# Projections by turns in two PSUM places, copied out between statistics and normalisation, in the first stage of an attention and mixture-of-experts block

**Profile.** The page is one execution under the profiler, slowest core; times in us unless marked ns, Lnnn a source line. Parts: engine busy times, 40 slices in busy tenths (PEclk is TensorE's granted clock), DMA queues, the critical chain, the costliest instruction groups (busy, mean ns, idle before and its releaser), DMA issues.

```text
span 1832.1 us, 30715 instructions
## 1 busy us (share of the span) xinstructions
PE 1652.5 (90%) x9092; PEld 750.2 (41%) x9092; DVE 1494.4 (82%) x4205; ACT 1442.9 (79%) x2787; POOL 1116.8 (61%) x1009
## 2 busy tenths in 40 slices
PE   7994898999889999999898999999989999998998
PEld 6731222222222222222222222222222599997887
DVE  6892577989789899988997889989889588866777
ACT  5693898989789899989997989989889787743332
POOL 3207067767677667767776767767676534365555
PEclk9997899999899999999999999999999999998999
DMA  5623011111111111111111111111221266532333
GB/s 192 250 72 109 9 47 41 48 44 41 44 47 44 50 41 48 50 43 50 42 43 42 49 40 49 49 42 50 65 67 38 61 205 193 159 124 81 107 110 103
DMA packets 80073, 136.87 MB, mean 75 GB/s; under 512 B 22336, under 2 KB 46528, under 8 KB 79936
## 3 DMA queue, kind: packets, MB, share of 16 engines
q0 software_dynamic: 31744, 69.27, 12.8%
q1 hardware_dynamic: 48192, 65.91, 10.8%
HBM read 95.24 MB, written 39.85 MB: 74 GB/s over the span
## 4 chain that ended last, share of the span: by engine, by line
ACT 43%; PE 35%; issue 8%; another core or an unknown queue 5%; DVE 2%; DMA 1%; SPq 0%; ACTq 0%; DVEq 0%
ACT arena L1077 24%; ACT arena L1125 17%; PE ps L891 15%; PE ps L929 14%; PE ps L903 5%; DVE hTs_low L1678 1%; PE ps L946 1%; DMA arena<-slot_inputs 1%; ACT arena L1129 1%; DVE arena L1702 0%; ACT ps L1112 0%; ACT hTe_high L1202 0%; DVE arena L1696 0%; ACT xstage L1237 0%
## 5 line engine op out<-in xcount | busy, mean ns | idle before, releaser
L725 POOL DMA_INDIRECT arena<-kv_rows,gidx x800 | 897.0, 1121 | 500.9 <-issue 220.8
L891 PE MATMUL ps<-arena,w2t 128*64 128x512 f32 x4096 | 977.3, 605 | 100.3 <-ACT arena L1125 59.0
L1125 ACT ACTIVATE arena<-ps,b 128x1024 f32<-128x1024 f32 x512 | 638.2, 1251 | 164.8 <-remote 109.9
L891 PEld LDWEIGHTS ps<-arena,w2t 128*64 128x64 f32 x4096 | 295.1, 138 | 774.0 <-issue 734.8
L1322 DVE TENSOR_SCALAR arena<-arena 128x256 f32<-128x256 f32 x1184 | 368.2, 369 | 121.2 <-remote 86.2
L1322 DVE TENSOR_SCALAR arena<-h_now 128x256 f32<-128x256 f32 x1184 | 372.8, 372 | 73.9 <-PE ps L891 37.6
L1077 ACT ACTIVATE arena<-ps,h_now 128x256 f32<-128x256 f32 x864 | 381.2, 636 | 0.0
L1077 ACT ACTIVATE arena<-ps,arena 128x256 f32<-128x256 f32 x756 | 334.1, 637 | 0.0
L903 PE MATMUL ps<-arena,w3win 128*32 128x512 f32 x2048 | 248.3, 603 | 35.4 <-ACT arena L1125 30.3
L903 PEld LDWEIGHTS ps<-arena,w3win 128*32 128x32 f32 x2048 | 53.6, 109 | 221.3 <-issue 122.0
L1496 DVE TENSOR_TENSOR arena<-arena 128x1152 f32<-128x1152 f32 (+4 forms) x160 | 100.8, 630 | 0.3
(11 more groups left out here) (157 smaller groups left out, 2106.3 us busy)
## 6 DMA issues: line engine op xcount, KB each, us to landing
arena<-kv_rows,gidx POOLq DMA_INDIRECT x800
slot_inputs<-arena SPq DMA_DIRECT2D x16, 640.0 KB, 3.8
arena<-slot_inputs SPq DMA_DIRECT2D x40, 256.0 KB
slot_outputs<-arena SPq DMA_DIRECT2D x40, 256.0 KB
arena<-in_L_attn_x_dram SPq DMA_DIRECT2D x16, 256.0 KB, 2.9
xn_rows<-arena SPq DMA_DIRECT2D x16, 256.0 KB, 3.8
arena<-in_L_attn_x_dram SPq DMA_DIRECT2D x8, 512.0 KB
arena<-xn_rows SPq DMA_DIRECT2D x8, 512.0 KB
```

The lines of the kernel that those rows point to most:

```text
L725: pool.indirect_dma_start(out=kvg[:, h, r, :], out_offset=None, in_=kv_dram, in_offset=bass.IndirectOffsetOnAxis(ap=gidx[:, h, r:r + 1], a ...
L891: last = nc.tensor.matmul(ps_l2(n)[v * G2:(v + 1) * G2, u, :], w2t[:, :], r1[:, n % R1, 4 * u + 2 * v:4 * u + 2 * v + 2, :], start=True, s ...
L1125: nc.scalar.activation(r2[:, n % R2, :].rearrange("p (u n) -> p u n", u=2), ps_l2(n), ACT.Relu, bias=b2[:, 0:1]).then_inc(r2_done, 1)
```

**Old kernel.**

- median of 3 runs: 1828.71 us (1817.86 to 1838.06)
- the profiled execution: its own time: 1833.82 us
- the profiled execution: its span: 1832.1 us
- TensorE (PE) busy over the span: 1652.5 us (90%)
- VectorE (DVE) busy: 1494.4 us (82%)
- ScalarE (ACT) busy: 1442.9 us (79%)
- 40 to 60 us, in the first stage: PE, DVE, ACT, POOL busy: 18.02, 16.60, 12.96, 5.45 us of 20
- the same stretch: granted TensorE clock, DMA share: 1.00, 0.70

**Reference program.**

```python
def reference(x, ...):
    xn = layernorm(x)                                  # first norm; kept, router and experts read it
    x = x + attention(xn, ...) + ffn(xn, ...)
    return x

def attention(x, ...):
    xn = (x - mean(x)) * rsqrt(var(x) + 1e-5) * gamma + beta      # second norm
    h = einsum('bsd,fd->bsf', xn, W1)
    pair = relu(h[:, :, None, :] - h[:, None, :, :] + b1)
    pair = relu(einsum('bijf,gf->bijg', pair, W2) + b2)
    sim = einsum('bijg,og->bijo', pair, W3)[..., 0] + b3[0]
    ...                                                # the 25 largest of each row of sim, diagonal set to 0
    qkv = einsum('bsd,ed->bse', xn, Wqkv) + bqkv
    ...                                                # 32 heads, softmax over the chosen 25
    return x + out

def ffn(x, ...):
    logits = einsum('td,de->te', x, router)            # 8 experts, 2 per token
    ...
    return routed + shared
```

**Patch.**

`ps_qkv` has two banks, 3 and 5, used by even and odd batches; the loops of TensorE and VectorE do two batches per iteration, with the first turn of TensorE ahead of the loop. `project(b)` waits for the copies of batch b - 2 instead of b - 1. VectorE copies the projections of b - 1 between the statistics and the normalisations of turn b. ScalarE's second copy of the transposed tokens (`xT1`) goes behind its second norm (`xn2T`). Two waits of VectorE's statistics stand by themselves (`wait_alone`: the wait, then an increment of a semaphore of its own).

```diff
-        ps_qkv = ps[:, 3, :].rearrange("p (h n) -> p h n", h=HALVES)
+        ps_qkv = [ps[:, bank, :].rearrange("p (h n) -> p h n", h=HALVES) for bank in (3, 5)]
...
-            def project(b):
+            def project(b, i, first=False):
...
-                pe.wait_ge(qkv_saved, START + b * 2)
+                if not first:
+
+                    pe.wait_ge(qkv_saved, b * 2 + (START - 2))
                 for h in range(HALVES):
                     for c in range(DC):
-                        last = nc.tensor.matmul(ps_qkv[:, h, 0:3 * KD], xn2T[:, c, h * P:(h + 1) * P], wqkvt[:, c, :],
+                        last = nc.tensor.matmul(ps_qkv[i][:, h, 0:3 * KD], xn2T[:, c, h * P:(h + 1) * P], wqkvt[:, c, :],
                                                 start=(c == 0), stop=(c == DC - 1))
...
-            with pe.Fori(0, NB - 1) as b:
+            def first_turn(b, i, first=False):
                 transpose_first(b + 1)
                 transpose_second(b)
                 router_logits(b + 1)
-                project(b)
+                project(b, i, first)
+
+            first_turn(0, 0, True)
+            with pe.Fori(0, NB // 2 - 1) as pair:
+                first_turn(pair * 2 + 1, 1)
+                first_turn(pair * 2 + 2, 0)
             transpose_second(NB - 1)
-            project(NB - 1)
+            project(NB - 1, 1)
...
                 nc.scalar.activation(xT1s, ps_t1, ACT.Copy).then_inc(xT1s_ready, 1)
+
+            def keep_tokens(b):
+
                 nc.scalar.activation(xT1[:, :, ds(b * S, S)], ps_t1, ACT.Copy).then_inc(xT1_kept, 1)
...
-            def keep_second(b, ahead=0):
+            def keep_second(b, ahead=0, tokens=None):
...
                     nc.scalar.activation(xn2T[:, c, :], ps_t2[:, c, :], ACT.Identity, scale=gamma[:, c:c + 1],
                                          bias=beta[:, c:c + 1]).then_inc(xn2T_ready, 1)
+                if tokens is not None:
+                    keep_tokens(tokens)
...
             keep_first(0)
+            keep_tokens(0)
...
-                keep_second(b)
+                keep_second(b, 0, b + 1)
...
-                    dve.wait_ge(ln_step[r], START + b * LN[r])
                     if r:
-                        dve.wait_ge(ln_step[0], START + (b + 1) * LN[0])
+                        dve.wait_ge(ln_step[r], START + b * LN[r])
+                        wait_alone(dve, "dve", ln_step[0], START + (b + 1) * LN[0])
+                    else:
+                        wait_alone(dve, "dve", ln_step[r], START + b * LN[r])
...
-            def save_projections(b):
+            def save_projections(b, i):
                 dve.wait_ge(qkv_ready, START + b + 1)
...
-            def both_layernorms(b):
+            def both_layernorms(b, i=None):
                 dve.wait_ge(x_loaded, b * 16 + 32)
                 statistics((b + 1, 0), (b, 1))
+                if i is not None:
+                    save_projections(b - 1, i)
                 normalize(b + 1, 0)
                 normalize(b, 1)
                 save_logits(b)
...
-            with dve.Fori(1, NB - 1) as b:
-                both_layernorms(b)
-                save_projections(b - 1)
+            with dve.Fori(0, NB // 2 - 1) as pair:
+                both_layernorms(pair * 2 + 1, 0)
+                both_layernorms(pair * 2 + 2, 1)
             statistics((NB - 1, 1))
             normalize(NB - 1, 1)
             save_logits(NB - 1)
-            save_projections(NB - 2)
+            save_projections(NB - 2, 0)
             rows_ahead()
-            save_projections(NB - 1)
+            save_projections(NB - 1, 1)
```

More of the change, by code:

```diff
@@ L1299, in save_logits @@
                 nc.vector.tensor_copy(logits[:, ds(b * HALVES, HALVES), :], ps_logit).then_inc(logits_saved, 1)
-            def save_projections(b):
+            def save_projections(b, i):
                 dve.wait_ge(qkv_ready, START + b + 1)
-                nc.vector.tensor_tensor(qao[:, ds(b * HALVES, HALVES), :], ps_qkv[:, :, 0:KD],
+                nc.vector.tensor_tensor(qao[:, ds(b * HALVES, HALVES), :], ps_qkv[i][:, :, 0:KD],
                                         bqkv[:, 0:KD].unsqueeze(1).to_broadcast([P, HALVES, KD]), ALU.add).then_inc(qkv_saved, 1)
                 dve.wait_ge(kv_stored, START + b * 16)
-                nc.vector.tensor_tensor(kvs, ps_qkv[:, :, KD:3 * KD],
+                nc.vector.tensor_tensor(kvs, ps_qkv[i][:, :, KD:3 * KD],
                                         bqkv[:, KD:3 * KD].unsqueeze(1).to_broadcast([P, HALVES, 2 * KD]), ALU.add)\
```

**Outcome.** The kernel now needs 2.0% more time.

The changed kernel takes 1864.55 us (median of 10 runs, 1854.56 to 1882.21) against 1829.3 us before (10 runs beside them): ratio 1.0204, 95% interval 1.0163 to 1.0245. It is slower: the medians lie 35 us apart, the ratio comes to 37 us. The forecast was 1848 us, range 1838 to 1860. The profiled execution took 1875.67 us, against 1833.82 us before. Ratios leave out an execution that is more than 1.5% above the fastest of its kernel, which here is one alone, of the changed kernel run once more.

What follows compares the result with a forecast made beforehand. The prediction took the first stage's 5.14 us ring to become a serial chain of 6.37 to 6.65 us; 1.23 to 1.51 us more over fourteen turns adds 17 to 21 us, about 19, giving 1848 us, range 1838 to 1860.

Steps and rivals of the forecast that it cites:

- the chain: First stage: transpositions, second norm, projection, copy, normalisation run serially; turn 6.37 to 6.65 us against 5.14 us.
- the sum: First-stage turn: 60.99 - 55.74 + 0.53 + 0.87 = 6.65 us, or 6.37 us with all of ScalarE's gain.
- a ring of TensorE, ScalarE and VectorE: First stage: three engines work in a ring, 5.14 us from one turn's first transposition to the next.
- the lower end of the forecast: First stage: 1.23 us more per turn, of a forecast 1.23 to 1.51 us.
- ScalarE's new order: First stage: moving the tokens' copy behind ScalarE's second norm gives at most 0.28 us per turn.
- the durations in the sum: First stage: TensorE's times taken from the trace before, such as the projection's 1.46 us, ending at 60.99 us.
- later stages only start later: Behind the first stage: later stages start later by the same amount and are otherwise untouched.
- The way to the other side: First stage: were the projection there in time, the copy would fill VectorE's 0.58 us; some 7 us shorter, 1821 us.

**Why the prediction was wrong: the chain was right, the clock was not in the sum.**

The main cause of the loss is the order on VectorE. The copy of a projection, moved ahead of the first normalisation, waits for a projection that TensorE has only finished at the end of its turn; the next turn's first transposition needs that normalisation. With only this copy put back behind the normalisations, and the rest of the change kept, the kernel took 0.9978 of the time before (0.9952 to 1.0004), against 1.0204 (1.0163 to 1.0245) for the whole change. The wait costs twice: it makes each turn longer, about 19 us in the stage, and TensorE, idle in it, falls to the lower clock level in parts of the stage, about 23 us.

**What bounds the stage: right.** The prediction read a ring of TensorE, ScalarE and VectorE with a turn of 5.14 us, little room on TensorE, and 0.58 us in each turn in which VectorE waits for GpSimd. A copy that waits for nothing, put into that gap, shortened the turn to 4.84 us.

**The serial chain: right, and near in size.** The prediction said that the normalisation would stand behind a copy that waits for the projection, and forecast turns of 6.37 to 6.65 us, 17 to 21 us more in fourteen turns. At full clock the changed kernel's turns are 6.32 to 6.49 us. With the gap in TensorE's work filled by transpositions that nothing reads, which keeps the chain and holds the clock at 1.00 behind the first turn, fourteen turns took 93.1 us against 74.4 us before: 18.7 us. Of these 2.5 us are the first turn's, which runs at the low level in each kernel (10.09 us here, 9.77 in the changed kernel, 7.56 before); the other thirteen grew by 1.24 us each, the lower end of the forecast. Inside the sum two small terms were off in opposite directions. The hand-over from the projection's end to the copy, 69.24 - 69.08 = 0.16 us, was left out. ScalarE's new order was bounded at 0.28 us; from the first transposition to the projection's end it is 5.25 us with the copy moved alone and 4.92 us with the whole change, 0.33 us less, and nearly all of it stands ahead of ScalarE's second norm (it starts 47.77 - 46.03 = 1.74 us and 65.58 - 64.16 = 1.42 us into the turn).

The Trainium skill, "TensorE: Matmul & The Clock Gate", in the section "Architectural detail: the array is 16× 32×32, not 1× 128×128", calls VectorE's queue a strict FIFO, first in, first out. The trace agrees: in a turn of the changed kernel VectorE's statistics are done at 67.62 us and GpSimd's inverse root at about 68.92 us, but the normalisation starts at 69.78 us, right behind the copy that waited for the projection.

**The step that failed: the durations in the sum.** The prediction took the projection's 1.46 us and all of TensorE's other work at the speed of the trace before, where the granted clock is 1.00, and its sum had no term for a clock that falls. The new wait leaves TensorE idle for 1.48 to 1.57 us in each turn, and with that its clock fell to the lower level, 0.50 of full, in stretches of the stage. There the projection took 2.77 us, and because the chain is serial each such microsecond went straight into the turn: ten of fourteen turns took 7.97 to 9.79 us, the first of them at the low level from its start, as before the change. In the profiled execution fourteen turns took 116.5 us, 42 us over before; with the gap filled it is 93.1 us. So about 19 us are the chain and about 23 us the clock. Eight transpositions a turn, which fill more than half of the gap, left three long turns beside the first and a ratio of 1.0116 (1.0077 to 1.0154); twelve, which fill it but for 0.17 to 0.26 us, left none beside the first, and 1.0056 (1.0017 to 1.0095). That later stages only start later held: behind the stage the profiled executions of the kernel before and of the changed one need 1736.4 and 1733.4 us.

The Trainium skill, the same page, section "A second HAM failure mode: psum-queue depth-cycling", tells of a kernel in which short idle times between groups of matmuls make the clock swing between its two levels. The trace agrees: with a gap of 1.48 to 1.57 us in each, turns at a granted clock of 0.50 stand between turns at 1.00. With the copy alone moved, in the kernel before, the same gap came without the swing from the fourth turn on.

**The way to the other side: its mechanism was real, in another kernel.** The prediction said that with the projection there in time, the copy would fill the 0.58 us and save some 7 us. With the copy of the batch two back in that place, the turn is 4.84 us, fourteen turns are 4.3 us shorter than before, less than the 7 us, and the kernel took 0.9928 of the time before (0.9893 to 0.9963).

**What stays open.** First, what decides whether the clock falls. With the copy moved alone in the old kernel, the gap per turn is the same 1.57 us and the turn is 6.82 us, yet behind the first three turns the clock stays at 1.00; with the whole change, at 6.4 us a turn, it falls again and again. So in the changed kernel the gap is needed for the fall, as filling it holds the clock, but the gap alone isn't enough. ScalarE's order, which shortens the chain, is one of the differences; it wasn't tried by itself. Second, the split of the loss holds for the stage as the traces have it: 19 us for the chain, 23 us for the clock. By the whole kernel's time on one chip, filling the gap gave back 34 us, and with it filled the kernel lost about 10 us (3 to 17); with the copy two back it won 7 to 19 us where the turns show 4.3. Behind the stage the profiled executions need 1701 to 1709 us in four kernels on one chip, 1704 and 1748 us in two on another (the filled gap, the fastest of its ten, and the changed kernel, the longest of its four), and 1733 and 1736 us in the first two. What makes them differ there stays open, so single microseconds of a ratio can't be ascribed to the stage.

**What to carry to other kernels.**

Before a consumer is moved ahead in an in-order queue, look up in the timeline when its producer ends. A second buffer frees the producer, but here the consumer gained only where it took the older buffer: the copy of the batch two back fits into the gap for nothing, the copy of the last batch adds 1.2 to 1.3 us a turn at full clock. And where a change opens a new gap in TensorE's work, price the work around it at both clock levels: here the chain cost 19 us in the stage and the clock that fell with its gaps another 23.

**What the runs showed of the hardware.**

The clock can fall in a stage in whose turns TensorE idles for no more than 1.57 us at a time, and work that nothing reads can hold it: twelve transpositions a turn, 1.47 us, brought the granted clock of the stage's 20 us stretches from 0.50 to 0.86 up to 1.00 and made the changed kernel faster (1.0056 of the time before, against 1.0242 without them on the same chip).

The granted clock's column can miss the start. From 10 to 20 us it says 1.00 in the kernel before, while the first transpositions of turn 1, at 12.14 us, take 1.09 us against 0.65 us later; in the changed kernel the same line takes 1.11 us where 0.50 is granted. That the clock is low there is inferred from these durations. Durations of one line, compared with itself, are the safer sign of the level.
